# Clustered attention of a decoder: kept parts and merges in column groups, counts and query sums in 104 and 128 columns, operand rows copied by DMA

**Profiler page.** The page is one execution under the profiler, slowest core; times in us unless marked ns, Lnnn a source line. Parts: engine busy times, 40 slices in busy tenths (PEclk is TensorE's granted clock), DMA queues, the critical chain, the costliest instruction groups (busy, mean ns, idle before and its releaser), DMA issues.

```text
span 1386.4 us, 16442 instructions
## 1 busy us (share of the span) xinstructions
PE 887.7 (64%) x5640; PEld 550.9 (40%) x5653; DVE 919.1 (66%) x2245; ACT 431.3 (31%) x909; POOL 158.7 (11%) x183
## 2 busy tenths in 40 slices
PE   5630353000424267888888666599988899998778
PEld 2310112000222137777777633332234455554545
DVE  3989864784457448999999989678642554453322
ACT  4310001000003022444444333247644554554122
POOL 3000122000000536000000050000001000000253
PEclk9875685555555577999999975599998999999789
DMA  4000001103000004000000051000017000000020
GB/s 121 1 0 0 0 0 19 6 0 47 1 0 1 0 1 86 7 0 0 0 0 0 0 67 28 12 6 10 9 38 196 0 1 0 1 1 0 10 68 14
DMA packets 38407, 26.06 MB, mean 19 GB/s; under 512 B 14415, under 2 KB 34319, under 8 KB 38227
## 3 DMA queue, kind: packets, MB, share of 16 engines
q1 hardware_dynamic: 37139, 23.84, 8.4%
q0 software_dynamic: 1216, 1.59, 0.4%
HBM read 17.71 MB, written 5.73 MB: 17 GB/s over the span
## 4 chain that ended last, share of the span: by engine, by line
DVE 40%; PE 38%; issue 8%; ACT 7%; POOL 4%; DMA 3%; DVEq 0%; POOLq 0%; ACTq 0%; another core or an unknown queue 0%; SPq 0%
PE banks L1924 4%; PE banks L1107 4%; DVE arena L1241 3%; DVE arena L1231 2%; PE banks L1952 2%; PE banks L1562 2%; DVE arena L632 2%; PE banks L2272 2%; PE banks L1087 2%; DVE arena L396 2%; DVE arena L1723 2%; PE banks L1489 2%; DVE arena L1722 2%; PE banks L1962 2%; PE banks L587 2%
## 5 line engine op out<-in xcount | busy, mean ns | idle before, releaser
L1107 PE MATMUL banks<-arena 128*128 128x100 f32 x1408 | 182.1, 288 | 21.3 <-ACT arena L1196 21.3
L1107 PEld LDWEIGHTS banks<-arena 128*128 128x128 f32 x1408 | 171.2, 201 | 25.7 <-ACT arena L1196 13.2
L2067 DVE TENSOR_REDUCE arena<-banks 128x1 f32<-128x589 f32 x64 | 49.3, 771 | 111.9 <-PE banks L1925 111.8
L587 PE MATMUL banks<-arena 32*32 32x1 f32 x152 | 19.8, 197 | 136.4 <-DVE arena L671 136.4
L115 POOL TENSOR_TENSOR rstd<-rstd,minus_half 128x8 f32<-128x8 f32 x7 | 11.6, 1651 | 699.5 <-DVE rstd L103 523.5
L1241 DVE TENSOR_TENSOR_SCAN arena<-arena 128x400 f32<-128x400 f32 x88 | 89.4, 1016 | 3.0
L1748 DVE TENSOR_REDUCE arena<-banks 128x2 f32<-128x1024 f32 x64 | 75.3, 1220 | 20.2 <-PE banks L1489 20.0
L1673 ACT ACTIVATE arena<-banks 128x512 f32<-128x512 f32 x128 | 67.0, 605 | 29.4 <-PE banks L1545 23.5
L1924 PE MATMUL banks<-arena 128*128 128x512 f32 x128 | 67.2, 607 | 6.6 <-ACT arena L1993 5.6
L587 PEld LDWEIGHTS banks<-arena 32*32 32x32 f32 x152 | 13.3, 134 | 143.6 <-issue 111.2
L1156 ACT ACTIVATE arena<-banks 128x400 f32<-128x400 f32 x88 | 44.3, 503 | 83.2 <-PE banks L1107 82.7
(11 more groups left out here) (458 smaller groups left out, 1904.3 us busy)
## 6 DMA issues: line engine op xcount, KB each, us to landing
w_m<-in_L_ffn_W_dram SPq DMA_DIRECT2D x2, 2048.0 KB, 11.9
arena<-in_L_ffn_W_dram SPq DMA_DIRECT2D x8, 256.0 KB, 5.3
clus_parts<-arena SPq DMA_DIRECT2D x1, 1536.0 KB, 5.2
w_m<-clus_parts SPq DMA_DIRECT2D x12, 128.0 KB
arena<-clus_parts SPq DMA_DIRECT2D x12, 128.0 KB
w_xWkv<-in_L_xattn_Wkv_dram SPq DMA_DIRECT2D x1, 1024.0 KB
arena<-moe_sorted SPq DMA_DIRECT2D x1, 967.5 KB, 6.7
moe_sorted<-arena SPq DMA_DIRECT2D x1, 960.0 KB, 10.4
```

Source lines behind the costliest of these rows:

```text
L587: pe.matmul(bank[0][0:32, i - 1:i], A["same16"][0:32, :], A["found"][0:32, i:i + 1], start=True, stop=True).then_inc(m.sem("warp_told"), 1)
L1107: ins = pe.matmul(out[:, four * 4 * CL:(four + 1) * 4 * CL], code[:, 2 * four + late, t], spread[:, p.b, 2 * four + late, :], start=True, ...
```

**Timings so far.**

| what | value |
| --- | --- |
| time, median of 3 runs | 1388.78 us (1387.77 to 1390.74) |
| the profiled execution's own time | 1388.13 us |
| its span in the trace | 1386.4 us |
| busy share of PE / DVE / ACT / POOL | 64% / 66% / 31% / 11% |
| chain that ended last: DVE / PE / ACT / POOL / DMA | 40% / 38% / 7% / 4% / 3% |
| maximum of scores, L1748 on DVE | x64, 75.3 us, 1220 ns each |
| stretch 793.0 to 826.3 us (set-up of the clusters): PE / DVE / POOL busy | 21.40 / 28.09 / 20.56 us |
| stretch 826.3 to 885.0 us (searches): PE / DVE / POOL busy | 29.01 / 54.36 / 1.80 us |
| stretch 885.0 to 925.8 us (kept parts, first scores): PE / DVE busy | 34.03 / 25.39 us |

**Computes.**

```python
oh = (labels[..., None] == jnp.arange(C)).astype(x.dtype)          # C = 25 clusters
cnt = oh.sum(2)
centroids = jnp.einsum('bhsc,bhsd->bhcd', oh, q) / jnp.maximum(cnt, 1)[..., None]
cs = jax.nn.softmax(jnp.einsum('bhcd,bhkd->bhck', centroids, k) * scale, axis=-1)
top_vals, top_idx = jax.lax.top_k(cs, TOP)                         # TOP = 32 keys per cluster
mass = top_vals.sum(-1)
qk_top = ...                                                       # each query on its cluster's 32 keys
new_vals = jax.nn.softmax(qk_top, axis=-1) * mass_tok[..., None]
base = jnp.take_along_axis(cs, ...labels..., axis=2)               # other keys keep the cluster's weight
improved = base.at[bI, hI, sI, idx_tok].set(new_vals)
out = jnp.einsum('bhsk,bhkd->bhsd', improved, v)
```

**Modification.** In the diff, the counts and query sums are made in four groups of 32 output partitions, four heads each, so that a quad's 104 (counts) or 128 (sums) columns replace 416 or 512; the one-hot labels are made in two halves, one for each batch, and the padding is written by ScalarE. The transposes of the one-hot labels move behind the first logits and in between the units. The operand rows that GpSimd filled for the second batch are copied from the first batch's by two DMAs. `um` keeps 32 columns for each unit, and the products of `based` and `merged` write four groups of 32 partitions instead of adding four products into 128. The masks get seven buffers instead of two. The first four scores are put into other banks and between the last steps of the last unit. Constants, memory layout and the signals of the transposes in `clus_scalar2` are cut here.

```diff
 def clus_tensor2(pe, m):
...
         for n in range(GB):
-            ins = pe.matmul(bank[2 + b][:, 0:H * MARKS], m.ones_b[:, :], marks[:, b * GB + n, :], start=(n == 0), stop=(n == GB - 1))
+            for quad in range(QUADS):
+                ins = pe.matmul(bank[2 + b][32 * quad:32 * (quad + 1), 0:4 * MARKS], m.ones_b[:, 0:32],
+                                marks[:, b * GB + n, quad * 4 * MARKS:(quad + 1) * 4 * MARKS], start=(n == 0), stop=(n == GB - 1),
+                                skip_group_check=True)
...
         ins.then_inc(s("clus_counted"), 1)
...
-    for b in range(B):
+
+    def query_sums(b):
+        pe.wait_ge(s("clus_vector_done"), ONEHOT_READY + b)
+        pe.wait_ge(s("clus_padded"), 1)
         for n in range(GB):
-            ins = pe.matmul(bank[b], q_tok[:, b * GB + n, :], onehot[:, b * GB + n, :], start=(n == 0), stop=(n == GB - 1))
+            for quad in range(QUADS):
+                ins = pe.matmul(bank[b][32 * quad:32 * (quad + 1), 0:P], q_tok[:, b * GB + n, 32 * quad:32 * (quad + 1)],
+                                onehot[:, b * GB + n, quad * P:(quad + 1) * P], start=(n == 0), stop=(n == GB - 1),
+                                skip_group_check=True)
...
     def logits(u):
...
-        b = u // QUADS
-        pe.matmul(logit_bank(m, u), centq[:, u, :], A["kT"][:, b * N:(b + 1) * N], start=True, stop=True).then_inc(s("clus_cs"), 1)
...
+        b, r = u // QUADS, slice(32 * (u % QUADS), 32 * (u % QUADS + 1))
+        pe.matmul(logit_bank(m, u), centq[r, b, :], A["kT"][r, b * N:(b + 1) * N], start=True, stop=True).then_inc(s("clus_cs"), 1)
+
+    query_sums(0)
+    pe.wait_ge(s("clus_centq"), 1)
+    logits(0)
+    query_sums(1)
+    turned_clusters(0)
+    turned_clusters(1)
+    pe.wait_ge(s("clus_centq"), B)
+    for u in range(1, LOGIT_RING):
         logits(u)
     for u in range(B * QUADS):
         if u and u + LOGIT_RING - 1 < B * QUADS:
             logits(u + LOGIT_RING - 1)
+        if u + 1 < QUADS:
+            turned_clusters(2 * u + 2)
+            turned_clusters(2 * u + 3)
+        if u == QUADS:
+            pe.wait_ge(s("clus_onehotT"), 4 * QUADS)
         b, quad = u // QUADS, u % QUADS
+        if u == B * QUADS - 1:
+            pe.wait_ge(s("clus_cs_exp"), B * QUADS - 2)
+            pe.wait_ge(s("clus_packed0"), 16 * PACKS)
+            pe.wait_ge(s("clus_bias_packed0"), 16 * 4 * QUADS)
...
+            scores(pe, m, 2)
         pe.wait_ge(s("clus_restT"), u + 1)
         for n in range(GB):
             ins = pe.matmul(bank[3][:, u * 32:(u + 1) * 32], A["restT"][:, n * P:(n + 1) * P],
                             v[:, b * GB + n, quad * 32:(quad + 1) * 32], start=(n == 0), stop=(n == GB - 1))
         ins.then_inc(s("clus_u"), 1)
...
+    scores(pe, m, 3)
+    scores(pe, m, FIRST)
     pe.wait_ge(s("clus_vector_done"), PARTS_READY)
...
-    for n in range(SCORES + LAG + 3):
+    pe.wait_ge(s("clus_s_max"), FIRST)
+    for n in range(FIRST + 1, SCORES + LAG + 3):
+        if n == 8:
+            for b in range(B):
+                pe.wait_ge(s(f"clus_packed{b}"), 16 * (PACKS + 2 * b))
+                pe.wait_ge(s(f"clus_bias_packed{b}"), 16 * 4 * QUADS)
         if n < SCORES:
             scores(pe, m, n)
-        if n < 8 and n % 2:
-            based(pe, m, n // 2)
+        if n - FIRST - 1 < 2 * B:
+            based(pe, m, n - FIRST - 1)
...
-        ins = pe.matmul(m.bank[4 + k], um[:, what, b * QUADS + quad, :], onehotT[:, quad, b * N:(b + 1) * N],
-                        start=(quad == 0), stop=(quad == QUADS - 1))
+        ins = pe.matmul(m.bank[4 + k][BLOCK * quad:BLOCK * (quad + 1), :], um[:, what, b * QUADS + quad, :],
+                        onehotT[:, quad, b * N:(b + 1) * N], start=True, stop=True)
...
     for what in (1, 0):
         for quad in range(QUADS):
-            ins = pe.matmul(m.bank[2 * b + 1 - what], merge[:, what, quad, :], sums[:, b * QUADS + quad, :], start=(quad == 0),
-                            stop=(quad == QUADS - 1))
+            ins = pe.matmul(m.bank[2 * b + 1 - what][BLOCK * quad:BLOCK * (quad + 1), :], merge[:, what, :],
+                            sums[:, b * QUADS + quad, :], start=True, stop=True)
         ins.then_inc(s("clus_merged"), 1)
...
 def clus_gpsimd2(pool, own, m):
...
-    pool.wait_ge(s("clus_vector_done"), ONEHOT_READY)
-    packed_gpsimd(pool, own, m, 1)
-    own(pool.memset(A["merge"], 0.0))
...
+    pool.wait_ge(s("clus_cs_max"), 1)
...
     for what in range(2):
-        for quad in range(QUADS):
-            own(pool.tensor_copy(merge[:, what, quad, 32 * quad:32 * (quad + 1)].rearrange("p (j d) -> p j d", d=DH), rows[:, what]))
+        own(pool.tensor_copy(merge[:, what], rows[:, what]))
     own(pool.memset(A["mparts"], 0.0))
...
     own(pool.memset(A["vw"], 1.0))
     own(pool.tensor_copy(A["vw"][:, 0:G * H * 2 * DH].rearrange("p (g h c) -> p g h c", g=G, h=H)[:, :, :, 0:DH],
                          A["v"].rearrange("p (g h d) -> p g h d", g=G, h=H)))
-    for b in range(B):
-        pool.wait_ge(s(f"clus_packed{b}"), 16 * PACKS)
     own(pool.memset(A["um"], 0.0))
     pool.sem_inc(s("clus_pool_done"), 1)
...
+    pads = A["onehot"].rearrange("p (n c) -> p n c", c=CP)[:, :, CL:]
+    act.wait_ge(s("means_marked"), GB * PASSES)
+    act.wait_ge(s("clus_parts_stored"), 16)
+    act.activation(pads, A["v"][:, 0:G * H * (CP - CL)].rearrange("p (n c) -> p n c", c=CP - CL), ACT.Copy, scale=0.0
+                   ).then_inc(s("clus_padded"), 1)
...
+        if u < QUADS:
+            turned_clusters(2 * u)
+            turned_clusters(2 * u + 1)
         if u:
...
     dve.wait_ge(s("clus_parts_stored"), 16)
...
-    dve.tensor_tensor(onehot[:, :, 0:CL], marks[:, :, 0:CL], marks[:, :, 1:], ALU.subtract).then_inc(s("clus_vector_done"), 1)
+    half = G * H // B
+    x, t = (A["rest"][:, k * N:k * N + n] for k, n in ((0, 4 * MARKS), (1, 4 * CL)))
+    x, t = x.rearrange("p (j c) -> p j c", j=4), t.rearrange("p (j c) -> p j c", j=4)
+    centq = A["centq"].rearrange("p (b j c) -> p b j c", b=B, j=4)
     for b in range(B):
-        x, t = (A[n][:, b * N:(b + 1) * N] for n in ("rest", "e"))
-        own(dve.memset(t, 1.0))
+        n = slice(b * half, (b + 1) * half)
+        dve.tensor_tensor(onehot[:, n, 0:CL], marks[:, n, 0:CL], marks[:, n, 1:], ALU.subtract).then_inc(s("clus_vector_done"), 1)
+        if b == 0:
+            own(dve.memset(A["centq"], 0.0))
+            own(dve.tensor_reduce(A["own_four"], m.blk8[:, ::DH].rearrange("p (quad j) -> p j quad", j=4), AX.X, ALU.add))
         dve.wait_ge(s("clus_counted"), b + 1)
-        own(dve.tensor_copy(x[:, 0:H * MARKS], bank[2 + b][:, 0:H * MARKS]))
-        x = x[:, 0:H * MARKS].rearrange("p (h c) -> p h c", h=H)
-        own(dve.tensor_tensor(t.rearrange("p (h c) -> p h c", h=H)[:, :, 0:CL], x[:, :, 0:CL], x[:, :, 1:], ALU.subtract))
+        own(dve.tensor_copy(x, bank[2 + b][:, 0:4 * MARKS].rearrange("p (j c) -> p j c", j=4)))
+        own(dve.tensor_tensor(t, x[:, :, 0:CL], x[:, :, 1:], ALU.subtract))
         own(dve.tensor_scalar(t, t, 1.0, None, ALU.max))
         own(dve.reciprocal(t, t))
-
-    centq = A["centq"].rearrange("p (b n) -> p b n", b=B)
-    for b in range(B):
         dve.wait_ge(s("clus_q_summed"), b + 1)
-        t = A["e"][:, b * N:(b + 1) * N]
-        own(dve.tensor_tensor(t, t, bank[b], ALU.mult))
-        dve.tensor_tensor(centq[:, b, :].rearrange("p (h c) -> p h c", h=H), t.rearrange("p (h c) -> p h c", h=H),
-                          m.blk8[:, ::DH].unsqueeze(2).to_broadcast([P, H, CP]), ALU.mult).then_inc(s("clus_centq"), 1)
+        own(dve.tensor_tensor(t, t, bank[b][:, 0:P].rearrange("p (j c) -> p j c", j=4)[:, :, 0:CL], ALU.mult))
+        dve.tensor_tensor(centq[:, b, :, 0:CL], t, A["own_four"].unsqueeze(2).to_broadcast([P, 4, CL]), ALU.mult
+                          ).then_inc(s("clus_centq"), 1)
     dve.wait_ge(s("clus_centq"), B)
...
+    def largest_score(n):
+        quad, j, half, at = n // 8, n // 2 % 4, n % 2, score_bank(n)
...
+        dve.tensor_reduce(mx[:, quad % 2, 2 * half:2 * half + 2, j], m.banks[:, at:at + 2, :], AX.X, ALU.max
+                          ).then_inc(s("clus_s_max"), 1)
+
+    for n in range(FIRST):
+        largest_score(n)
     dve.wait_ge(s("clus_pool_done"), SLOTS_READY)
     dve.wait_ge(s("clus_u"), B * QUADS)
...
-        took = bank[3][r, 0:256].rearrange("p (b q n) -> p b q n", b=B, q=QUADS)[:, :, :, c]
-        mass = A["mass"][r, :].rearrange("p (b q) -> p b q", b=B).unsqueeze(3).to_broadcast([BLOCK, B, QUADS, DH])
+        took = bank[3][r, 0:256].rearrange("p (u n) -> p u n", u=B * QUADS)[:, :, c]
+        mass = A["mass"][r, :].unsqueeze(2).to_broadcast([BLOCK, B * QUADS, DH])
         for what, src in enumerate((took, mass)):
-            to = um[r, what]
-            dve.tensor_copy(to[:, :, 0:3 * step].rearrange("p b (q n) -> p b q n", q=3)[:, :, :, c], src[:, :, 0:3])
```

(139 more changed lines are left out.)

2 lines of the change are left out of this document (removed).

**After the run.** Faster: a run takes 2.6% less time than it did.

| | before | after |
| --- | --- | --- |
| time, median | 1389.55 us | 1353.75 us |
| ratio after / before | | 0.9743, 95% interval 0.9726 to 0.976 |
| profiled execution: time, span | 1388.13, 1386.4 us | 1353.7, 1351.9 us |

35.8 us faster; the kernel after, run once more, took 1351.51 us (ratio 0.9728, interval 0.9711 to 0.9744).

What follows compares the result with a forecast made beforehand. The prediction took the clustered attention to be bound in three places by one chain of waits through few engines while others idle. Savings of 20, 11 to 12 and 7.5 us, together 38.5, gave 1350 us, between 1343 and 1359.

Steps and rivals of the forecast that it cites:

- three places: Clustered attention: set-up before the first top-eight search, first scores to ninth maximum, and merges; together 38.5 us saved.
- the set-up: From the means' last marks to the first top-eight search; 30.5 us from the subtract to become 10 to 11, 20 saved.
- the stretch behind: Between the first scores' maxima and the merges, bound by TensorE; it should keep its length.
- the merges: Third place: merges of 7.06 and 3.69 us on the chain become about 2.0 and 1.0, 7.5 us saved.
- the searches: The eight searches following the set-up, VectorE's alone; they were to stay as they are.
- The second place: From the first scores to the ninth's maximum, 19.9 us becomes some 8, 11 to 12 us saved.
- The price of a part: Second place: each kept part as four 32-column matmuls side by side, a form taking 1.00 us for eight instructions.
- The way to the other side: TensorE, less busy beforehand, gets half clock in the stretch before the merges; kernel near 1435 us; slower given 0.02.

**Why the prediction was right.**

The kernel took 1353.75 us, 35.8 us less than before, and 1351.51 when run again, 38.1 us less than the kernel before measured beside it. The forecast was 1350 us, between 1343 and 1359, from a sum of 38.5 us in three places. In the traces the span fell by 34.5 us: 19.3 in the set-up, 9.7 to the first maxima, 2.0 in the stretch behind and 7.4 in the merges, less 0.6 in the searches and 3.3 behind the merges. The three places came out near their forecasts. That the total lay so near has some luck in it, since the forecast had neither the 2.0 us in the stretch behind nor the losses.

**The main cause, the set-up.** The forecast was that the stretch from the start of the subtract to the first search would shrink by 20 us, because VectorE would work on 104 columns in place of 512, GpSimd would no longer pack beside it, and the transposes of the clusters would go behind the logits. The stretch shrank from 30.5 to 12.3 us, by 18.2. Another 1.1 us came ahead of it and was in no term: the padding that VectorE wrote before the subtract is now written by ScalarE. Together that is 19.3 us (31.64 to 12.37 from the last marks to the first search), over half of all that was saved. The forecast's own terms (two half subtracts of 1.75 us, two count chains of 1.5, two query sums showing 1 to 2 each, 3 for the rest) add up to 11.5 to 13.5 us and not to the 10 to 11 that it wrote, so they meant 17 to 19 saved, which is what came.

Most of it is VectorE's own path, from the start of the subtract to the last product of the means: 25.8 us before, 9.25 after. The kernel before, with the start of the subtract at 795.07:

```profile
798.69 6.92 POOL L989 MEMSET arena<- 32x8192 f32 x1 [255.35 <-DVE arena L1686]
...
801.53 4.36 DVE L1694 TENSOR_SCALAR arena<-arena 128x512 f32<-128x512 f32 x1
...
805.92 3.35 DVE L1695 RECIPROCAL arena<-arena 128x512 f32<-128x512 f32 x1
...
819.50 1.38 DVE L1702 TENSOR_TENSOR arena<-arena,blk 128x512 f32<-128x512 f32 x1
...
821.03 5.61 PE L1430 MATMUL banks<-arena 128*128 128x512 f32 x8 [3.92 <-DVE arena L1702]
```

With GpSimd's packing alone moved away in the kernel before, this path took 18.8 us: by that, 7.0 of the 16.6 us are GpSimd's work beside VectorE. The maximum with 1.0 (the guard for empty clusters) on 512 columns went from 4.36 us to 0.43. In the kernel before it began at 801.53, while GpSimd filled a tile from 798.69 to 805.61, and ended at 805.89, right behind it: it reads as VectorE waiting the filling out. The Trainium skill, "SBUF — State Buffer", section on the two separate sides, says that some VectorE instructions and GpSimd share a pair of ports as an exclusive lock for a whole instruction; these rows agree. The other 9.6 us are left for the narrow columns and the new order of the work (the reciprocal takes 0.78 us against 3.35, twice); that is a difference between traces, and the narrow columns were not run alone.

Before, the logits waited for VectorE (3.92 us), whose path was the longer one. After, VectorE is ready so early that the transposes would be the limit: with all of them put back ahead of the logits the set-up grew again by 8.7 us, with VectorE idle for 10.32 us, and the kernel took 1360.93 us, 7.2 more. So the shares don't simply add; each shows only until the other limit is met.

**The searches.** They were to stay; they grew by 0.6 us (58.51 to 59.10), since ScalarE's copies of the transposes now run beside them and VectorE once waits 0.5 us for an exponential. With the transposes put back in front that went (58.55 us).

**The second place, the kept parts and the first scores.** Forecast: from the first score products, once the kept parts are written, to the ninth maximum of scores some 8 us in place of 19.9, because four maxima would be taken while VectorE waited for the last unit anyway and the four parts would cost 1.00 us each side by side. Counted this way it came: from the score products at 874.93 to the ninth maximum at 883.29 8.4 us pass, 11.6 less. But the early maxima are not all free. The start of the writes in the kernel before, and the fourth maximum and the start of the writes in the kernel after:

```profile
890.09 0.20 DVE L1739 COPY arena<-banks 32x48 f32<-32x48 f32 x1 [5.35 <-PE banks L1447]
```

```profile
872.12 1.23 DVE L1776 TENSOR_REDUCE arena<-banks 128x2 f32<-128x1024 f32 x1 [1.37 <-PE banks L1527]
873.26 0.20 DVE L1789 COPY arena<-banks 32x64 f32<-32x64 f32 x1
```

The fourth waits for a score product that stands behind the last unit's products in TensorE's queue, so the writes begin 7.9 us after the end of the last search (865.38) and not 6.0 (884.12 in the kernel before). From the last search's end to the ninth maximum 10.4 us went; to the end of the first eight maxima 9.7 (26.26 to 16.58). The delay of 1.9 us, which the forecast put at nothing, less 0.6 us by which the writes got shorter, is the difference between 11.6 and 10.4.

The price of a part was too low as well: 1.00 us was read from a stretch at full clock, but here TensorE came out of small products at half clock. "Some 8 us" was written without its terms, so it can't be said where it made up for this. The busy times of the kernel after in stretches (start and end, length, busy PE, PEld, DVE, ACT, POOL with counts, granted clock, share and rate of DMA):

```profile
866.00:870.00 4.00, 2.56 (x11) 1.68 (x10) 2.83 (x3) 1.95 (x3) 0.00 (x0) 0.50 0.12 32
870.00:875.00 5.00, 3.00 (x11) 1.55 (x12) 3.52 (x11) 0.00 (x0) 0.00 (x0) 0.50 0.00 0
875.00:880.00 5.00, 5.00 (x20) 0.60 (x20) 3.42 (x3) 0.60 (x1) 0.00 (x0) 0.56 0.00 0
880.00:885.00 5.00, 4.61 (x32) 0.99 (x28) 4.16 (x10) 2.38 (x4) 0.00 (x0) 1.00 0.00 0
```

The clock is at half, 1.2 GHz, until about 880 and then full, 2.4 GHz; the timeline has the parts beside it:

```profile
875.90 1.94 PE L1537 MATMUL banks<-arena 128*32 128x512 f32 x8
...
878.73 1.40 PE L1537 MATMUL banks<-arena 128*32 128x512 f32 x8
878.84 1.23 DVE L1776 TENSOR_REDUCE arena<-banks 128x2 f32<-128x1024 f32 x1 [1.58 <-PE banks L1527]
...
880.60 1.06 PE L1537 MATMUL banks<-arena 128*32 128x512 f32 x8
```

The first part cost 1.94, the second 1.40, and only then 1.06; VectorE waited 1.58 us for the scores between them. Side by side is worth what the form promised all the same: at full clock a part takes 1.06 us, where the four added products of a part took 3.60 in the kernel before, 3.4 times as long. The Trainium skill, "TensorE: Matmul & The Clock Gate", Part 3 on packing small matmuls, gives 2.38 times for three column tiles of 32; no run here has three, and the 3.4 for four is in line with it. Of the gain in this place, 3.6 us are the early scores: with the first four issued behind the last unit, the stretch to the first maxima took 20.18 us in place of 16.58.

**The stretch after it.** It was to keep its length. From the first eight maxima to the first merge it lost 2.0 us (90.70 to 88.74), of which 0.7 lie before the ninth maximum and are in the 10.4 above. Before, the granted clock fell to 0.71 between 915 and 920 us, at the start of the products by key; after, it stayed at 1.00 from 880 on. That may account for part of it; it was not tested by itself.

```profile
915.00:920.00 5.00, 3.73 (x11) 1.28 (x11) 4.52 (x5) 1.08 (x2) 0.00 (x0) 0.71 0.09 22
```

**The merges.** Forecast 7.5 us, from two pieces of 7.06 and 3.69 us that were to become 2.0 and 1.0 (7.75 by these terms). They became 1.72 and 1.10. The stretch lost 7.4, and the merges put alone into the kernel before made that 7.4 us faster (1382.26 us against 1389.61).

**The way to the other side.** The fear was that TensorE, less busy, would not get its full clock in the long stretch behind. It got it: a granted clock of 1.00 in the whole stretch, 85.26 us busy of 88.97. A granted clock of 0.50 came elsewhere, behind the merges, in the last output product (2.08 us against 1.16), in both traces of the kernel after. It costs 0.9 us: with four filler matmuls in the idle time before it the product took 1.16 us and the time to the next stage's first large product went from 20.05 back to 19.12 us. A further 2.4 us that the first trace lost behind that product did not come back in the second. 1.7 of them lie some 51 to 56 us behind it, where the granted clock was 0.67 in the first trace and 1.00 in the second. That isn't the change's doing: the kernel before had 1.00 at this place, and 0.66 with nothing but GpSimd's packing moved. The cause of the last 0.7 us stays open.

**What to carry to other kernels.**

Where a chain passes through one engine, look first at what stands in front of it in another engine's queue without being needed there: eight groups of transposes ahead of the logits cost 8.7 us in the kernel after, though neither engine was busy all the time. It costs only once the other path is the shorter one. Products that fill only 32 output columns are better put side by side in four groups than added up in 128: here 1.06 us in place of 3.60. And price such a product at the clock of the place where it will stand, not of the place where it was measured.

**What the runs showed of the hardware.**

A VectorE instruction on 512 32-bit columns took 4.36 us while GpSimd filled a tile of 32x8192 beside it, and 0.43 us with GpSimd quiet, ten times less. Not every instruction is held up: the subtraction of 400 columns took 0.58 us beside that filling and 0.58 with GpSimd quiet (and 1.40 beside GpSimd's casts), and the reciprocal of 512 columns 3.35 us beside the casts and without them.

After 3.7 us without a matmul TensorE came back at half clock in three traces (granted clock 0.50, 2.08 us for the product; the kernel after twice, and the kernel before with the merges alone) and at full clock in two (0.94 and 1.00, 1.16 us; the kernel after with the transposes first, and with the first scores behind).
